# Reordering the convolution pipeline and the routing pipeline of a MetaFormer block

### What does this kernel compute?

```python
def reference(x, ...):                       # x: (8, 512, 64, 64) f32
    x = x + _L0_conv_ref(_ln_c(x), ...)      # filtered leaky ReLU
    t = _to_tokens(x)                        # 32768 tokens of 512
    t = t + _L0_ffn_ref(_ln_t(t), ...)       # mixture of 64 experts
    return _from_tokens(t, x)

def _L0_conv_ref(x, bias, up_filter, down_filter):
    y = _upfirdn2d_sep(x, up_filter, 2, 1, (11, 10, 11, 10), 4.0)
    y = y + bias[None, :, None, None]
    y = jnp.where(y >= 0, y, y * 0.2) * sqrt(2)
    y = jnp.clip(y, -256, 256)
    return _upfirdn2d_sep(y, down_filter, 1, 2, (0, 0, 0, 0), 1.0)

def _gate(x2, gate_w, gate_b):               # T = 32768, G = 8, E = 64, K = 8
    scores = sigmoid(x2 @ gate_w.T)
    s = (scores + gate_b).reshape(T, G, E // G)
    group_scores = top_k(s, 2)[0].sum(-1)
    top_groups = top_k(group_scores, 4)[1]
    ...                                      # other groups masked with -inf
    idx = top_k(s, K)[1]
    w = jnp.take_along_axis(scores, idx, axis=1)
    return (w / w.sum(-1, keepdims=True) * 2.5, idx)

# each expert takes its first 1024 tokens, silu(x w1) * (x w3), then w2, weighted sum
```

### Which lines change?

Convolution: on ScalarE and VectorE the order inside an iteration changes. VectorE begins with the clip, then v's low half, output, w's low half, statistics, and ends with the leaky step of the following group (lag 6 instead of 7). ScalarE begins with v's high half and z's high half, then w high, x high, z rest columns, and ends with the relu of the following group. GpSimd takes z's low half and the corner with lag 7 instead of 8.

```diff
             def lead(k, u, stats_too):          # gpsimd
-                g, on = gated(k, 8)
-                s = u % 2
+                g, on = gated(k, 7)
+                s, o = u % 2, 1 - u % 2
                 if on:
                     pool.wait_ge(s_zh, g + 1)
                     wait(pool, s_wmm, g - 1)
-                    pool.tensor_tensor(ZD[1][:, s].rearrange("p a b -> p (a b)"), zk[:, s],
+                    pool.tensor_tensor(ZD[1][:, o].rearrange("p a b -> p (a b)"), zk[:, o],
...
             def lead(k, u, stats_too):          # scalar
                 s, o = u % 2, 1 - u % 2
-                g, on = gated(k, 7)
-                if on:
-                    for n, (a, b) in enumerate(PARTS_Z):
-                        act.wait_ge(s_zmm, 2 * g + n + 1)
-                        wait(act, s_zk, 2 * (g - 1) + n + 1)
-                        act.activation(zr[:, a:b], z_ps[:, a:b, 0:3 * UP], ACT.Relu, scale=0.2).then_inc(s_zr, 1)
                 g, on = gated(k, 5)
                 if on:
                     ...                         # v high
+                g, on = gated(k, 7)
+                if on:
+                    act.wait_ge(s_clip, g + 1)
+                    wait(act, s_wmm, g - 1)
+                    wait(act, s_zc, g - 1)
+                    act.activation(ZD[0][:, o].rearrange("p a b -> p (a b)"), zk[:, o], ACT.Copy).then_inc(s_zh, 1)
+                g, on = gated(k, 9)
+                if on:
+                    ...                         # w high
                 if s == 0:
                     ...                         # x high
-                g, on = gated(k, 9)
-                ...                             # w high
-                g, on = gated(k, 7)
-                ...                             # z high
                 g, on = gated(k, 8)
                 if on:
                     ...                         # z rest columns
+                g, on = gated(k, 6)
+                if on:
+                    for n, (a, b) in enumerate(PARTS_Z):
+                        act.wait_ge(s_zmm, 2 * g + n + 1)
+                        wait(act, s_zk, 2 * (g - 1) + n + 1)
+                        act.activation(zr[:, a:b], z_ps[:, a:b, 0:3 * UP], ACT.Relu, scale=0.2).then_inc(s_zr, 1)
...
             def lead(k, u, stats_too):          # vector
                 s, o = u % 2, 1 - u % 2
-                g, on = gated(k, 0)
-                if on and stats_too:
-                    part(state["n"] + 1, g % G, u)
                 g, on = gated(k, 7)
                 if on:
-                    ...                         # leaky, written to zk[:, o]
+                    dve.wait_ge(s_zk, 2 * g + 2)
+                    dve.tensor_scalar(zk[:, o], zk[:, o], CLAMP, None, ALU.min).then_inc(s_clip, 1)
                 g, on = gated(k, 5)
                 ...                             # v low
-                g, on = gated(k, 9)
-                ...                             # w low
-                g, on = gated(k, 7)
-                ...                             # clip
                 g, on = gated(k, 10)
                 ...                             # out
+                g, on = gated(k, 9)
+                ...                             # w low
+                g, on = gated(k, 0)
+                if on and stats_too:
+                    part(state["n"] + 1, g % G, u)
+                g, on = gated(k, 6)
+                if on:
+                    wait(dve, s_zl, g - 1)
+                    ...                         # leaky, written to zk[:, s]
```

```diff
-                past(0, 5)
+                past(0, 6)                      # now ahead of the wait for the scores
...
+            def normed(b, s):                   # gpsimd
+                pool.wait_ge(s_dd, step(b, "rstd"))
+                pool.sem_inc(s_pass, 1)
+                wait(pool, s_xl, b)
+                ...
+                for i in range(TB):
+                    m = pool.tensor_scalar(xn[:, i], xt[:, s, i], mv[:, i, 0:1], rstd[:, i:i + 1], ALU.subtract, ALU.mult)
+                m.then_inc(s_xn, 1)
             def iteration(b, blk, q, s):        # gpsimd
-                x_lo(b + 1, 1 - s)
+                x_lo(b, s)
+                normed(b + 1, 1 - s)
...
             def iteration(b, blk, q, s):        # scalar
-                deviation(b + 1)
-                scored(b + 1)
-                act.wait_ge(s_dd, step(b, "edge"))
-                ...                             # all 32 step rows of batch b
-                normed(b + 1, 1 - s)
-                copied(b + 2, s)
+                first = isinstance(b, int) and b == 0
+                for i in range(TB - 1):
+                    if not first:
+                        past_tile(b - 1, 1 - s, i)
+                deviation(b + 1)
+                if not first:
+                    past_tile(b - 1, 1 - s, TB - 1)
+                copied(b + 2, s)
+                x_hi(b, s)
+                scored(b + 1)
...
+        @block2.scalar                          # after the loop: the last batch
+        def _(act):
+            for i in range(TB):
+                for k in range(TOPK):
+                    m = edge_row(act, last % 2, i, k)
+            m.then_inc(s_fa, 1)
```

More of the change, by code:

```diff
@@ L246, in lead @@
                     wait(pool, s_wmm, g - 1)
-                    pool.tensor_tensor(ZD[1][:, s].rearrange("p a b -> p (a b)"), zk[:, s],
-                                       ZD[0][:, s].rearrange("p a b -> p (a b)"), ALU.subtract).then_inc(s_zl, 1)
+                    pool.tensor_tensor(ZD[1][:, o].rearrange("p a b -> p (a b)"), zk[:, o],
+                                       ZD[0][:, o].rearrange("p a b -> p (a b)"), ALU.subtract).then_inc(s_zl, 1)
                     pool.wait_ge(s_zl, g + 1)
-                    pool.tensor_tensor(ZC16[:, s], Z16[:, s, :, CG:CG + 1, MAIN:UP].broadcast_to([P, 2, CG, REM]),
+                    pool.tensor_tensor(ZC16[:, o], Z16[:, o, :, CG:CG + 1, MAIN:UP].broadcast_to([P, 2, CG, REM]),
                                        corner_mask.rearrange("p (a c r) -> p a c r", a=1, r=REM)
@@ L306, in lead @@
                                    ACT.Copy).then_inc(s_vh, 1)
+                g, on = gated(k, 7)
[6 more added lines that the diff above has]
+                if on:
+                    act.wait_ge(s_wmm, g + 1)
+                    wait(act, s_omm, g - 1)
+                    act.activation(WR[0][:, o], wr_ps[:, 0:(CG + 1) * H], ACT.Copy).then_inc(s_wh, 1)
                 if s == 0:
@@ L417, in lead @@
                                       ALU.subtract).then_inc(s_vl, 1)
-                g, on = gated(k, 9)
-                if on:
-                    dve.wait_ge(s_wh, g + 1)
-                    dve.tensor_tensor(WR[1][:, o], wr_ps[:, 0:(CG + 1) * H], WR[0][:, o], ALU.subtract).then_inc(s_wl, 1)
-                g, on = gated(k, 7)
-                if on:
-                    dve.wait_ge(s_zk, 2 * g + 2)
-                    dve.tensor_scalar(zk[:, o], zk[:, o], CLAMP, None, ALU.min).then_inc(s_clip, 1)
                 g, on = gated(k, 10)
@@ L431, in lead @@
                                       ring[:, slot(g), :], ALU.add).then_inc(s_ob, 1)
+                g, on = gated(k, 9)
+                if on:
+                    dve.wait_ge(s_wh, g + 1)
+                    dve.tensor_tensor(WR[1][:, o], wr_ps[:, 0:(CG + 1) * H], WR[0][:, o], ALU.subtract).then_inc(s_wl, 1)
+                g, on = gated(k, 0)
+                if on and stats_too:
+                    part(state["n"] + 1, g % G, u)
+                g, on = gated(k, 6)
+                if on:
+                    wait(dve, s_zl, g - 1)
+                    for n, (a, b) in enumerate(PARTS_Z):
+                        dve.wait_ge(s_zr, 2 * g + n + 1)
+                        dve.scalar_tensor_tensor(out=zk[:, s, a * 3 * UP:b * 3 * UP].rearrange("p (a b) -> p a b", b=3 * UP),
+                                                 in0=z_ps[:, a:b, 0:3 * UP], scalar=-CLAMP, in1=zr[:, a:b], op0=ALU.max,
+                                                 op1=ALU.min).then_inc(s_zk, 1)
             state = {"n": -1}
@@ L677, in route_phase @@
         st6, mv = sb("st6", [P, TB, 6]), sb("mv", [P, TB, 2])
-        ve, sd, rstd, nrstd, nmr = (sb(n, [P, TB]) for n in ("ve", "sd", "rstd", "nrstd", "nmr"))
+        ve, sd, rstd, nrstd = (sb(n, [P, TB]) for n in ("ve", "sd", "rstd", "nrstd"))
         lg, sc, sg, sm = (sb(n, [P, TB, E]) for n in ("lg", "sc", "sg", "sm"))
@@ L721, in route_phase @@
         s_stx, s_str = [sem("xt_stored0"), sem("xt_stored1")], [sem("rows_stored0"), sem("rows_stored1")]
-        s_fin, s_sl = sem("last_steps"), sem("slots_stored")
+        s_fin, s_fa, s_sl = sem("last_steps"), sem("last_past_lo"), sem("slots_stored")
         at = {}
@@ L744, in blocks @@
             over_blocks(eng, flags, NI, BPI // QB, one)
-        PRO, DSTEPS = 16, 70
+        PRO, DSTEPS = 15, 69
         def step(b, name):
@@ L758, in hi_row, with edge_row @@
```

(79 more changed lines are left out.)

### Where does the old version spend its time?

One profiled execution on the slowest core, in us unless ns is written; L12 is line 12 of the kernel. 1 busy time (PEld: TensorE's weight loads), 2 busy tenths in 40 slices (PEclk: granted clock), 3 DMA queues, 4 the chain that ended last, 5 costly groups with the idle time before them and its releaser, 6 DMA issues. The chain is left out here.

```text
span 6919.2 us, 180965 instructions
## 1 busy us (share of the span) xinstructions
PE 5461.1 (79%) x64000; PEld 3846.6 (56%) x64001; DVE 4341.0 (63%) x8947; ACT 3715.6 (54%) x6112; POOL 4134.2 (60%) x3009
## 2 busy tenths in 40 slices
PE   3787777787777778777654555499999999999984
PEld 2666666666666666666544444355555555555544
DVE  6777777777777777766556666455555444555531
ACT  2666666666666666666566666444444444444431
POOL 3777777777777777777311011156666666666641
PEclk9999999999999999999866666699999999999996
DMA  6322333223332332212322222378888888888868
GB/s 133 87 84 81 87 87 87 79 85 87 87 88 77 88 87 81 65 60 66 106 94 84 95 89 83 96 165 174 174 174 174 174 174 174 174 174 174 174 131 313
DMA packets 851877, 824.28 MB, mean 119 GB/s; under 512 B 570418, under 2 KB 637106, under 8 KB 851764
## 3 DMA queue, kind: packets, MB, share of 16 engines
q1 hardware_dynamic: 727840, 507.73, 24.7%
q0 software_dynamic: 122304, 314.64, 22.3%
q10 hardware_dynamic: 1620, 0.64, 0.0%
HBM read 382.47 MB, written 440.40 MB: 119 GB/s over the span
## 5 line engine op out<-in xcount | busy, mean ns | idle before, releaser
L247 POOL TENSOR_TENSOR z<-z_leaky,z 128x1242 f16<-128x1242 f32 x512 | 1263.8, 2468 | 663.5 <-ACT z L323 628.7
L323 ACT ACTIVATE z<-z_leaky 128x1242 f16<-128x1242 f32 x512 | 634.3, 1239 | 1142.5 <-DVE z_leaky L425 1142.5
L409 DVE SCALAR_TENSOR_TENSOR z_leaky<-z_ps,z_relu 128x828 f32<-128x828 f32 (+1 forms) x1024 | 775.8, 799 | 736.0 <-ACT z_relu L300 736.0
L1320 POOL DMA_INDIRECT tokens<-e_y,e_scatter_ids x512 | 797.7, 1558 | 627.6 <-ACT e_y L1366 510.5
L442 PE MATMUL z_ps<-c_up_cols_hi,v_hi 128*128 128x138 f16 (+1 forms) x5120 | 947.6, 230 | 0.0
L442 PE MATMUL z_ps<-c_up_cols_lo,v_hi 128*128 128x138 f16 (+1 forms) x5120 | 934.7, 224 | 0.0
L442 PE MATMUL z_ps<-c_up_cols_hi,v_lo 128*128 128x138 f16 (+1 forms) x5120 | 934.3, 224 | 0.0
L442 PE MATMUL w_ps<-c_down_main_hi,z 128*128 128x64 f16 x8192 | 446.9, 194 | 584.3 <-issue 430.8
L442 PEld LDWEIGHTS w_ps<-c_down_main_hi,z 128*128 128x128 f16 x8192 | 396.9, 98 | 726.1 <-issue 725.9
L1433 PE MATMUL e_h_ps<-e_xt_hi,e_w_hi 128*128 128x512 f16 x2048 | 776.9, 379 | 1.0 <-DVE e_xt_lo L1386 1.0
L1433 PE MATMUL e_h_ps<-e_xt_lo,e_w_hi 128*128 128x512 f16 x2048 | 777.0, 379 | 0.0
(11 more groups left out here) (229 smaller groups left out, 16130.3 us busy)
## 6 DMA issues: line engine op xcount, KB each, us to landing
e_w_f<-w_dram SPq DMA_DIRECT2D x192, 512.0 KB, 5.6
normed_rows<-zeros SPq DMA_DIRECT2D x132, 576.0 KB, 4.8
tokens<-zeros SPq DMA_DIRECT2D x132, 512.0 KB, 4.8
x_ring<-x_dram SPq DMA_DIRECT2D x128, 512.0 KB, 4.1
out_dram<-out_sb SPq DMA_DIRECT2D x512, 128.0 KB, 2.0
normed_rows<-r_rows SPq DMA_DIRECT2D x28, 1152.0 KB, 4.4
r_xs<-out_dram SPq DMA_DIRECT2D x31, 1024.0 KB, 5.2
tokens<-r_xt SPq DMA_DIRECT2D x28, 1024.0 KB, 6.5
```

Of the source, the lines that this page charges most:

```text
L247: pool.tensor_tensor(ZD[1][:, s].rearrange("p a b -> p (a b)"), zk[:, s], ZD[0][:, s].rearrange("p a b -> p (a b)"), ALU.subtract).then_in ...
L323: act.activation(ZD[0][:, o].rearrange("p a b -> p (a b)"), zk[:, o], ACT.Copy).then_inc(s_zh, 1)
L409: dve.scalar_tensor_tensor(out=zk[:, o, a * 3 * UP:b * 3 * UP].rearrange("p (a b) -> p a b", b=3 * UP), in0=z_ps[:, a:b, 0:3 * UP], scalar ...
L1320: pool.indirect_dma_start(xtok, bass.IndirectOffsetOnAxis(ap=scatter_ids[:, s, t:t + 1], axis=0), yb[:, s, t], None, compute_op=ALU.add).t ...
```

### How fast was the old version?

| what | value |
|---|---|
| busy over the span: PE, DVE, ACT, POOL | 79%, 63%, 54%, 60% |
| convolution, about 0 to 3,330 us: one group | 6.26 us |
| routing, about 3,350 to 4,390 us: one batch | 37.11 us |
| experts and last stage, from about 4,400 us | 2,500 us |
| conv VectorE: leaky (two parts), v low, w low, clip, out, statistics | 1.52, 0.80, 0.75, 1.19, 0.41, 0.64 us |
| conv ScalarE: relu (two parts), v high, w high, z high, z rest columns | 1.25, 0.82, 0.65, 1.24, 0.32 us |
| conv GpSimd: z low, corner | 2.4, 0.47 us |
| routing ScalarE: normalisation, high half, token copy, table load | 2.91, 1.91, 1.86, 1.28 us |
| routing VectorE: first of the scores to variance, waits left out | 16.7 us |
| routing VectorE: positions to logits | 4.2 us |
| routing TensorE: turn, list products, counts, gate | 3.65, 8.44, 0.75, 7.09 us |
| routing GpSimd: low half | 4.08 us |

### What happened to the run time?

Change in run time: -1.3%.

The changed kernel takes 6819.31 us, the median of 4 runs (6817.65 to 6824.88), against 6914.4 us of the kernel before in the same comparison: ratio 0.9865, 95% interval 0.9853 to 0.9877. It is 95 us faster, where about 380 us were expected. The span of the profiled execution fell from 6919.2 to 6816.3 us.

The account below looks back on a forecast made before the run. Waits between ScalarE and VectorE were taken to pace the convolution, and VectorE's waits to lengthen routing's batches. 6914 - 170 (convolution) - 213 (routing) + 4 (last step rows) = 6535 us, 8 in 10 between 6450 and 6650.

Parts of the forecast that it names:

- a ring of waits between ScalarE and VectorE: Convolution: no engine is full; waits of ScalarE and VectorE in turn, together 6.24 us a group, set the pace.
- the new ring: Convolution after the change: clip, z high, w high, w low, statistics and leaky in turn make 5.8 us a group.
- the 0.33 us a group that were forecast: Convolution: 5.93 us expected per group, 0.33 less, times 512 groups: 170 us saved.
- the old ring: Convolution before: relu to leaky 0.87 us, leaky to clip 2.78, clip to z high 1.22, to next relu 1.37.
- The base: Convolution: the starting time per group, taken as 6.26 us for each of 512 groups.
- The way to slower that the prediction named: Convolution: denser products halve TensorE's clock, 9.9 instead of 5.9 us in half the groups, +1,000 us; chance of slower 0.03.
- the step rows one batch behind: Routing: step rows of the previous batch, with normalisation on GpSimd, remove VectorE's 7.98 us wait for the token copy.
- the wait for the counts: Routing: VectorE's second wait, 6.36 us before, behind all 64 list products, stays after the change.
- a batch takes 29.5 us: Routing: a batch falls from 37.11 to 29.5 us, 7.6 less, times 28: 213 us saved.
- the sentence that GpSimd has room: Routing: GpSimd, with 4.1 plus some 5 us of work, has room for the normalisation.
- The table load of 1.28 us: Routing: a table load of 1.28 us follows the square root, ahead of the last step rows, within the batch's 29.5.
- The last 16 list products: Routing: the last quarter of the list products takes 2.1 us, ahead of the counts, within the batch's 29.5.

### Why was the prediction right in its direction and wrong in its size?

The kernel became faster, 6819.3 us against 6914.4, by 95 us. The prediction was 6535 us with a range from 6450 to 6650, and the result lies outside it. 152 of the missing 284 us are the convolution's, and nearly all the rest routing's.

**The main cause: in the convolution the pace was set by a ring through GpSimd, which the change left as it was.** The ring is z's high half (ScalarE), z's low half, the corner step and a layer-norm step (all GpSimd), and the end of VectorE's clip, which lets the next high half start. A clip that starts while the layer-norm step runs ends 0.66 us after that step, whenever it started; this held for 502 of 512 groups before and 426 after. The ring's links add up to 6.31 us before and 6.34 after, and these are the times of a group. The change moved VectorE's and ScalarE's steps around, and the clip only stood still for longer, 1.36 us instead of 1.24. An edit that kept the order on VectorE and ScalarE and held GpSimd's layer-norm step back until the clip was over left 91 of the 512 clips held up: the kernel took 6687.8 us, and in the first image, where no clip was held up, a group took 5.65 us instead of 6.33. Two other orders bring the clip to its place before the layer-norm step starts, so that it goes first: with the statistics alone moved ahead of w's low half the kernel took 6463.2 us and a group 5.50, with w's high half alone moved ahead of z's high half it took 6305.7 us and a group 5.22. In the changed kernel itself that happens in the last image, which has no statistics: there a group fell from 6.30 to 5.50, and this is where the convolution's 18.5 us come from (46 us gained there, 27 lost ahead of it).

**The step that failed there.** The prediction said that a ring of waits between ScalarE and VectorE sets the pace, and left GpSimd out. In its sum for the new ring, 5.8 us (clip 1.2, z high 1.15, w high 0.65, w low 0.7, statistics 0.6, leaky 1.5), the clip stands with 1.2 us as if that were its length. It is 0.81 when GpSimd is idle; the rest is standing still, and its end depends on GpSimd and not on the steps ahead of it. So taking the low halves of v and w out from between leaky and clip could not bring the 0.33 us a group that were forecast. The new ring itself was sized fairly well: with no clip held up its distances, from the clip on, are 0.90, 1.15, 0.67, 0.74, 0.66 and 1.54, together about 5.65. In the changed kernel they are 1.43, 1.15, 0.66, 0.89, 0.67 and 1.54, together 6.34. That the old ring, read as 6.24 us, agreed with the time of a group was no proof that it set the pace: the distances around any closed loop of steps add up to that time, and the clip's standing still filled what was missing.

The base was also read short: 6.26 us a group from instruction counts and 6.24 from one turn, where it is 6.31 between boundaries and 6.40 with the step across the boundary of two images. That step was not in the sum, and it grew by 2.5 us; its cause was not looked for. The way to slower that the prediction named, TensorE's clock at half under denser products, did not occur: the granted clock was 0.99 in the convolution before and after, and still 0.99 with w's high half moved ahead, where TensorE was busy 912 of 1000 us.

**Routing: the structure was right, GpSimd was not free.** The prediction said that the step rows one batch behind remove VectorE's wait for the token copy, that the wait for the counts stays, and that a batch takes 29.5 us. The first two came true. From the gate-bias addition of the scores to the counts' result it gave 24.3 us, and the trace has 15.2 to the variance and 7.7 beyond, 22.9. The last stretch, from there to the next scores, was to take 5.2 us and takes 10.6, and a batch 33.5. Of the 5.4 missing there, 2.5 are the comparison r_over, which stands still until GpSimd's low half ends (2.92 us on the mean, 0.42 before), some 0.4 are two casts beside GpSimd's normalisation, and 1.8 are six rows is_hi, which the change itself puts into this stretch; the rest was not split. The failed step is the sentence that GpSimd has room, "4.1 plus some 5": room in time it had, though its normalisation takes 8.2 to 9.3 us, but VectorE's instructions are held up beside its steps. With the normalisation on ScalarE and GpSimd's low half inside VectorE's wait for the counts, the kernel took 6711.0 us, 108 less, and a batch 29.69. That this is the predicted batch is in part luck: it is 22.3 and 7.4 us, where 24.3 and 5.2 had been said. Moving only the low half earlier gained 13 us, hardly clear of the noise, since another VectorE step then stood still in place of the first. Moving only the normalisation gained 30.

Two smaller errors in the stretch before the counts cancel. The table load of 1.28 us behind the square root did not occur: in the batch looked at, the step rows start 0.11 us after the root does. The last 16 list products took 3.39 us where 2.1 had been expected from a quarter of 8.44, since TensorE, after an idle time of 4.82 us, ran them at 0.21 us each; the granted clock was 0.54 there, so nearly all of it at the lower of its two levels, 1.2 GHz. The 40 before took 0.115 us each at a clock of 1.00.

The base was off here too: the batch that was read took 37.11 us, the mean of 27 batches is 35.88. The saving was therefore 2.4 us a batch, where 7.6 had been forecast, and 1.2 of the 5.2 missing are the base's. The shorter tail (15.4 us less from the last scores to the experts) was not in the prediction, which had put 4 us more there; its cause was not looked for.

### What carries over to other kernels?

Distances from start to start, added up around a closed loop of steps, give the time of a turn whether that loop sets the pace or not. So write down the loops through every engine, with means over many groups, and look for a step whose time varies from group to group: it may be filling slack, and what ends it sets the pace. Then change the order and see whether that step's end moves. Work given to GpSimd is not free for VectorE although both have time left; look at what VectorE does while it runs, and put it inside one of VectorE's waits, or let VectorE's step go first. If a gain is the difference of two rings of nearly the same length, its range must include zero.

### What did the runs show of the hardware?

A VectorE instruction that starts while a GpSimd instruction runs can stand still until that ends. It was so for the clip (f32, from SBUF to SBUF: 0.81 us alone, up to 1.88; its time is 0.66 us plus what is left of GpSimd's layer-norm step), for r_over (two f32 inputs in SBUF: 0.42 alone, up to 3.60) and for the mask step (0.29 alone, 2.07). The instructions that read PSUM, such as v's low half (0.80 beside a running GpSimd and elsewhere) and the positions (0.42), were not touched. It also works the other way: where the clip was there first, with the statistics moved ahead, GpSimd's subtraction took 1.85 us instead of 1.27. The Trainium skill, page "SBUF — State Buffer", section "Who interferes with whom", says this: VectorE in a two-port mode and GpSimd exclude each other for the whole instruction, and so do VectorE with two inputs in SBUF and a GpSimd instruction that reads SBUF; whoever is first goes on. The traces agree with it in both directions. That the clip and the mask step, which have one input, ran in a two-port mode is not shown by any row.

GpSimd needs 2.07 us for a subtract and multiply with two per-partition scalars on 128x512 f32, and up to 2.77 beside VectorE's work, where its plain multiplication of two tiles of that size takes 1.27 us. ScalarE does the same normalisation in 2.92 us for all four.
